# Block transposes of P and K in five instructions instead of eight, the last group's residual added by TensorE, and a new order in the last step

### What does this kernel compute?

```python
def reference(x, adj, bias, W_lang, W_grav, W_V, W_O, gate_logit, log_sigma):   # x: 128 x 64 x 512
    h = layernorm(x + einsum('bnf,nm->bmf', x, adj * adj) + bias)
    z_l, z_g, v = h @ W_lang.T, h @ W_grav.T, h @ W_V.T
    zn  = z_l / max(norm(z_l), EPS)
    A_l = max(zn @ zn.T, 0) * not_eye
    sq  = sum(z_g * z_g)
    d2  = max(sq + sq.T - 2 * z_g @ z_g.T, 0)
    A_g = exp(-d2 / (2 * exp(log_sigma) ** 2)) * not_eye
    K   = w_l * rownorm(A_l * adj) + (1 - w_l) * rownorm(A_g * adj)      # w_l = sigmoid(gate_logit)
    return layernorm(h + (K @ v) @ W_O.T)
```

### Which lines change?

`turn_p` and `turn_k` turn 32x32 blocks. Before, eight instructions moved the eight block positions of two 64-row halves, each over 32 rows. Now one instruction over all 128 rows turns every block within its own rows, which is final for the blocks on the diagonal, and four instructions over 32 rows write the crossed blocks after a wait for it. In the last group the tiles 2 and 3 no longer pass through `add_z`: a product with the identity puts h into the PSUM bank, the K product is added onto it, and statistics and normalisation read the bank. In the last step both K products of group 14 are issued ahead of the Gram product, the row transposes come behind projection 9, VectorE finishes group 14 before the diagonals, and GpSimd's and ScalarE's work on group 14 comes earlier.

```diff
--- before.py
+++ after.py
@@ -210,7 +210,9 @@
         sq_eps_done = sem("sq_eps_done")
         inv_ready = sem("inv_ready")
         floors_ready = sem("floors_ready")
+        p_own = sem("p_own")
         p_turned = sem("p_turned")
+        kt_own = sem("kt_own")
         rows_done = sem("rows_done")
         s2_done = sem("s2_done")
         x0_done = sem("x0_done")
@@ -420,6 +422,12 @@
                                         ident[:, :])
                 last.then_inc(rows_done, 1)
 
+            def residual(g, p):
+
+                pe.wait_ge(z_added, NP * g)
+                pe.wait_ge(x0_done, g + 1)
+                pe.matmul(z_bank(p)[:, :], ident[:, :], h_sb[g % 3][:, p, :], start=True, stop=False)
+
             def apply_k(g, h):
 
                 pe.wait_ge(kt_turned, g + 1)
@@ -437,7 +445,7 @@
                 for c in range(2):
                     for a in range(2):
                         last = pe.matmul(z_bank(2 * h + a)[half(c), :], KT[half(a), h, half(c)], u_sb[half(a), 2 * h + c, :],
-                                         start=True, stop=True, tile_position=(a * N, c * N))
+                                         start=g < NG - 1 or h == 0, stop=True, tile_position=(a * N, c * N))
                 last.then_inc(ku_done, 2)
 
             def step(g, tail=True):
@@ -556,18 +564,20 @@
             project(g, 2)
             project(g, 3)
             project(g, 4)
+            apply_k(g - 1, 0)
             project(g, 5)
             project(g, 6)
             project(g, 7)
-            apply_k(g - 1, 0)
+            apply_k(g - 1, 1)
             gram(g)
-            apply_k(g - 1, 1)
             project(g, 8)
+            project(g, 9)
             rows(g)
-            project(g, 9)
             project(g, 10)
             project(g, 11)
             apply_k(g, 0)
+            residual(g, 2)
+            residual(g, 3)
             apply_k(g, 1)
 
         @block.scalar
@@ -614,7 +624,8 @@
 
             def normalise_out(g, p):
                 act.wait_ge(z_scale, 2 * g + p // 2 + 1)
-                act.activation(h_sb[g % 3][:, p, :], h_sb[g % 3][:, p, :], ACT.Identity, scale=z_rs[:, p:p + 1],
+                src = z_bank(p)[:, :] if g == NG - 1 and p >= 2 else h_sb[g % 3][:, p, :]
+                act.activation(h_sb[g % 3][:, p, :], src, ACT.Identity, scale=z_rs[:, p:p + 1],
                                bias=z_nb[:, p:p + 1]).then_inc(o_ready, 1)
 
             def step(g, tail=True):
@@ -734,15 +745,15 @@
             evict(g, 6)
             evict(g, 7)
             copy_p(g)
+            normalise_out(g - 1, 0)
+            evict(g, 8)
+            normalise_out(g - 1, 1)
+            evict(g, 9)
+            normalise_out(g - 1, 2)
             exp_g(g)
-            evict(g, 8)
-            evict(g, 9)
+            normalise_out(g - 1, 3)
             evict(g, 10)
-            normalise_out(g - 1, 0)
             evict(g, 11)
-            normalise_out(g - 1, 1)
-            normalise_out(g - 1, 2)
-            normalise_out(g - 1, 3)
             normalise_out(g, 0)
             normalise_out(g, 1)
             normalise_out(g, 2)
@@ -808,13 +819,15 @@
 
                 dve.wait_ge(shift_done, g + 1)
                 B = N // 2
+                dve.transpose(P_turned[:, :, :], P_sb[:, :, :, :, :].rearrange("r h s c j -> r (h s c) j")).then_inc(
+                    p_own, 1)
+                dve.wait_ge(p_own, g + 1)
                 for a in range(2):
                     for i in range(2):
-                        for j in range(2):
-                            row, col = a * N + i * B, a * N + j * B
-                            last = dve.transpose(
-                                P_turned[col:col + B, :, i * B:(i + 1) * B],
-                                P_sb[row:row + B, :, :, :, j * B:(j + 1) * B].rearrange("r h s a j -> r (h s a) j"))
+                        row, col = a * N + i * B, a * N + (1 - i) * B
+                        last = dve.transpose(
+                            P_turned[col:col + B, :, i * B:(i + 1) * B],
+                            P_sb[row:row + B, :, :, :, (1 - i) * B:(2 - i) * B].rearrange("r h s c j -> r (h s c) j"))
                 last.then_inc(p_turned, 1)
 
             def add_p(g):
@@ -873,12 +886,13 @@
                     dve.wait_ge(ku_done, NP * g)
                 B = N // 2
                 K_t = KT[:, :, :].rearrange("r h (c j) -> r (h c) j", c=2)
+                dve.transpose(K_t, K_sb[:, :, :]).then_inc(kt_own, 1)
+                dve.wait_ge(kt_own, g + 1)
                 for a in range(2):
                     for i in range(2):
-                        for j in range(2):
-                            row, col = a * N + i * B, a * N + j * B
-                            last = dve.transpose(K_t[col:col + B, :, i * B:(i + 1) * B],
-                                                 K_sb[row:row + B, :, j * B:(j + 1) * B])
+                        row, col = a * N + i * B, a * N + (1 - i) * B
+                        last = dve.transpose(K_t[col:col + B, :, i * B:(i + 1) * B],
+                                             K_sb[row:row + B, :, (1 - i) * B:(2 - i) * B])
                 last.then_inc(kt_turned, 1)
 
             def add_z(g, p):
@@ -889,6 +903,10 @@
             def count_z(g, p):
                 dve.wait_ge(z_added, NP * g + p + 1)
                 dve.bn_stats(z_bn[:, p, :], h_sb[g % 3][:, p, :]).then_inc(z_counted, 1)
+
+            def count_last_z(g, p):
+                dve.wait_ge(ku_done, NP * g + NP)
+                dve.bn_stats(z_bn[:, p, :], z_bank(p)[:, :]).then_inc(z_counted, 1)
 
             def gather_z(g, h):
                 dve.wait_ge(z_counted, NP * g + 2 * h + 2)
@@ -1037,38 +1055,36 @@
             g = NG - 1
             double_lo(g)
             add_z(g - 1, 0)
+            add_z(g - 1, 1)
             count_z(g - 1, 0)
-            add_z(g - 1, 1)
             count_z(g - 1, 1)
+            gather_z(g - 1, 0)
+            add_z(g - 1, 2)
+            add_z(g - 1, 3)
+            count_z(g - 1, 2)
+            count_z(g - 1, 3)
+            gather_z(g - 1, 1)
             diagonals(g)
             shift(g)
-            add_z(g - 1, 2)
             turn_p(g)
             add_p(g)
             weigh(g)
             coefficients(g)
-            gather_z(g - 1, 0)
-            add_z(g - 1, 3)
             combine(g)
             turn_k(g)
-            count_z(g - 1, 2)
-            count_z(g - 1, 3)
             add_z(g, 0)
-            gather_z(g - 1, 1)
+            add_z(g, 1)
             count_z(g, 0)
-            add_z(g, 1)
             count_z(g, 1)
-            add_z(g, 2)
             gather_z(g, 0)
-            add_z(g, 3)
-            count_z(g, 2)
-            count_z(g, 3)
+            count_last_z(g, 2)
+            count_last_z(g, 3)
             gather_z(g, 1)
 
             dve.wait_ge(z_scale, 2 * g + 2)
             settle(dve)
             last_rows = h_sb[g % 3][:, NP - 1, :]
-            dve.tensor_scalar(last_rows, last_rows, z_rs[:, NP - 1:NP], z_nb[:, NP - 1:NP], ALU.mult,
+            dve.tensor_scalar(last_rows, z_bank(NP - 1)[:, :], z_rs[:, NP - 1:NP], z_nb[:, NP - 1:NP], ALU.mult,
                               ALU.add).then_inc(o_last_ready, 1)
 
         @block.gpsimd
@@ -1130,9 +1146,9 @@
             for g in range(1, NG - 1):
                 step(g)
             g = NG - 1
-            columns(g)
             scale_z(g - 1, 0)
             scale_z(g - 1, 1)
+            columns(g)
             scale_z(g, 0)
             scale_z(g, 1)
```

### What does the profiler show before the change?

How to read it: one execution, slowest core, us unless ns; L and a number is a source line. 1 busy time by engine, 2 the same in 40 slices (tenths; PEclk the granted TensorE clock), 3 DMA queues, 4 the chain that set the end, 5 groups by cost and what they waited for, 6 DMA issues and landing times.

```text
span 590.1 us, 10012 instructions
## 1 busy us (share of the span) xinstructions
PE 574.5 (97%) x3681; PEld 445.5 (75%) x3681; DVE 437.9 (74%) x1022; ACT 296.8 (50%) x516; POOL 140.5 (24%) x344
## 2 busy tenths in 40 slices
PE   8999999999999999999999999999999999999991
PEld 6887868687786868688686868778686868868770
DVE  4934796859689695959779586968968595977586
ACT  4644427365462636456372746546263644637323
POOL 0202103132321304132320313232130413222022
PEclk9999999999999999999999999999999999999997
DMA  8813030321313031131304022131304110100003
GB/s 287 203 31 71 1 72 19 84 60 54 72 72 72 24 112 29 53 90 56 72 37 107 19 83 61 54 72 72 72 19 113 32 55 18 54 1 37 37 0 142
DMA packets 20783, 38.67 MB, mean 66 GB/s; under 512 B 2176, under 2 KB 2176, under 8 KB 20736
## 3 DMA queue, kind: packets, MB, share of 16 engines
q1 hardware_dynamic: 20736, 38.05, 22.8%
HBM read 21.27 MB, written 16.78 MB: 64 GB/s over the span
## 4 chain that ended last, share of the span: by engine, by line
PE 93%; DVE 4%; issue 1%; DMA 1%; ACT 0%; POOL 0%; SPq 0%; POOLq 0%; DVEq 0%
PE ring L388 63%; PE bank_s L407 10%; PE bank_z L361 3%; PE bank_y L348 3%; PE bank_y L361 2%; PE bank_z L439 2%; PE bank_s L348 2%; PE bank_y L439 2%; PE ring L490 2%; PE ring L513 1%; DVE KT L880 1%; DVE z_bn L891 1%; DMA yT<-in_L_gnn_W_lang_dram 1%; DVE P_turned L815 1%; PE bank_y L419 1%
## 5 line engine op out<-in xcount | busy, mean ns | idle before, releaser
L576 ACT ACTIVATE yT<-ring 128x512 f32<-128x512 f32 x128 | 72.6, 593 | 138.0 <-PE ring L388 138.0
L388 PE MATMUL ring<-hT_hi,T_hi 128*128 128x512 f32 x320 | 127.5, 399 | 0.0
L388 PE MATMUL ring<-hT_hi,T_lo 128*128 128x512 f32 x320 | 124.8, 390 | 0.0
L388 PE MATMUL ring<-hT_lo,T_hi 128*128 128x512 f32 x288 | 112.4, 390 | 0.0
L388 PE MATMUL ring<-M_hi,hT_hi 128*128 128x512 f32 x256 | 102.7, 401 | 0.0
L388 PE MATMUL ring<-M_hi,hT_lo 128*128 128x512 f32 x256 | 100.2, 392 | 0.0
L388 PE MATMUL ring<-M_lo,hT_hi 128*128 128x512 f32 x256 | 99.7, 390 | 0.0
L780 DVE TENSOR_TENSOR hT_lo<-hT,hT_hi 128x512 fp32r<-128x512 f32 x64 | 42.3, 681 | 76.2 <-ACT hT L576 76.1
L388 PEld LDWEIGHTS ring<-hT_hi,T_hi 128*128 128x128 f32 x320 | 60.1, 188 | 23.9 <-issue 12.2
L585 ACT ACTIVATE h_sb<-h_sb,y_nb,y_rs 128x512 f32<-128x512 f32 x64 | 52.1, 815 | 50.1 <-POOL y_nb L1086 50.1
L1081 POOL TENSOR_SCALAR y_ve<-y_mv 128x2 f32<-128x2 f32 x32 | 7.6, 237 | 264.9 <-DVE y_mv L774 263.6
(11 more groups left out here) (135 smaller groups left out, 820.9 us busy)
## 6 DMA issues: line engine op xcount, KB each, us to landing
x_sb<-in_x_dram SPq DMA_DIRECT2D x32, 512.0 KB, 6.4
out_dram<-h_sb SPq DMA_DIRECT2D x60, 256.0 KB, 2.0
yT<-in_L_gnn_W_lang_dram SPq DMA_DIRECT2D x4, 256.0 KB, 3.2
yT<-in_L_gnn_W_grav_dram SPq DMA_DIRECT2D x1, 1024.0 KB, 7.6
h_sb<-in_L_gnn_W_V_dram SPq DMA_DIRECT2D x1, 1024.0 KB, 11.3
h_sb<-in_L_gnn_W_O_dram SPq DMA_DIRECT2D x1, 1024.0 KB, 12.7
out_dram<-h_sb SPq DMA_DIRECT2D x8, 128.0 KB, 2.4
bias_bc<-in_L_gnn_bias_dram SPq DMA_DIRECT2D x1, 256.0 KB, 8.4
```

The lines of the kernel that those rows point to most:

```text
L388: last = pe.matmul(ring[ring_of(g, k)][:, :], a, b, start=n == 0, stop=n == len(terms) - 1)
L576: return act.activation(dst, src, ACT.Copy, scale=scale)
```

### How long did it take before?

| | before |
|---|---|
| median of 3 runs | 592.41 us |
| the profiled execution, its span | 591.92 us, 590.1 us |
| granted TensorE clock, mean | 0.994 |
| busy: PE | 574.5 us (97%) |
| busy: VectorE | 437.9 us (74%) |
| busy: ScalarE | 296.8 us (50%) |
| busy: GpSimd | 140.5 us (24%) |
| chain that ended last | PE 93%, DVE 4%, issue 1%, DMA 1% |

### Faster or slower?

The kernel needs nearly the same time, 0.49% less.

| | before | after |
|---|---|---|
| median of 9 runs each | 591.5 us | 589.03 us |
| range | 590.91 to 593.02 | 587.78 to 589.8 |
| profiled execution, its span | 591.92, 590.1 us | 588.76, 587.0 us |
| busy: PE | 574.5 us | 576.0 us (98%) |
| busy: VectorE | 437.9 us | 409.8 us (70%) |

The medians are 2.5 us apart. The ratio (not that of the two medians) is 0.9951, 95% interval 0.994 to 0.9962, which makes about 2.9 us (591.5 x 0.0049, 2.2 to 3.5), and the two profiled spans differ by 3.1.

What follows compares the result with a forecast made beforehand. TensorE was taken to bound the kernel up to the last group, VectorE's chain behind that group's Gram product. Savings of 4.9 us, 1.0 for the later Gram product and 0.9 of losses gave -3.0: 589.4 us, range 588.2 to 591.2.

Steps and rivals of the forecast that it cites:

- The steady groups give nothing: Groups 0 to 14: TensorE bounds the kernel up to the last group, so their shorter transposes buy nothing.
- The transposes, 1.8 us: Behind the last group's Gram product: P's transposes take 1.0 us less than 3.57, K's 0.8 less than 2.52.
- The later Gram product, +1.0 us: Last group: both halves of group 14's K product stand ahead of the Gram product, which begins 1.0 us later.
- Group 14's work off VectorE's chain, and the last group's two additions: Behind the last Gram product: group 14's add_z 1.3 us, bn_stats 0.3, gathers 0.3, last group's add_z 1.2 less.
- Losses by the late row transposes and the late exp, 0.9 us: Last group: row transposes behind two projections, exp behind a late eviction and a normalisation; scheduling losses together 0.9 us.
- the two holds named: Last group: the late row transposes, at about 568.6, and the late exp may each hold VectorE 0.1 to 0.4 us.
- The identity products hide: Last group: identity products, estimated at 0.85 us each, fit under VectorE's add_z and bn_stats of the first two tiles.
- The feared way to the other side: Last group: 128-row transposes take four times 32-row ones, saving nothing; identity products delay the last K product 1 us: 592.2.

### Why was the prediction right, and which of its terms were not?

The change made the kernel 2.9 us faster by the ratio (0.9951, interval 0.994 to 0.9962), 2.5 by the medians (591.5 and 589.03 us) and 3.1 by the spans of the two profiled executions. The main cause is the shorter turning of P and K in the last group: put alone into the kernel before, it shortened the stretch from the end of the last Gram product to the end of the last bn_stats from 21.95 to 20.12 us, 1.8 us. Handing two additions to TensorE gives 1.0 in the traces (0.85 in the medians), and the new order 0.2. Together these are about the 3.1 us of the traces. In both profiled executions the granted clock was 1.00 until the last product had ended.

The account below goes along VectorE. Of the kernel before it uses these rows (start us, us):

```profile
564.13 0.43 DVE L803 TENSOR_TENSOR P_sb<-P_sb,sq 128x256 f32<-128x256 f32 x1
564.47 0.68 DVE L886 TENSOR_TENSOR h_sb<-bank_y,h_sb 128x512 f32<-128x512 f32 x1
...
572.75 0.17 DVE L855 TENSOR_TENSOR coef<-recs,mixw 128x8 f32<-128x8 f32 x1
...
573.14 0.69 DVE L886 TENSOR_TENSOR h_sb<-bank_y,h_sb 128x512 f32<-128x512 f32 x1
573.74 0.68 DVE L860 TENSOR_TENSOR XW<-X,coef 128x512 f32<-128x512 f32 x1
...
578.67 0.67 DVE L886 TENSOR_TENSOR h_sb<-bank_z,h_sb 128x512 f32<-128x512 f32 x1
```

and of the changed kernel, for the row transposes on TensorE and exp on ScalarE:

```profile
568.38 0.38 PE L421 MATMUL bank_y<-ident,inv_rep 128*128 128x128 f32 x2
```

```profile
569.77 0.50 ACT L623 ACTIVATE E_g<-S,inv_2s 128x256 f32<-128x256 f32 x1
```

- **The steady groups give nothing.** The forecast held that TensorE bounds them. VectorE became 23.8 us less busy between 65 and 520 us, and TensorE stayed busy for the full 455 us. Right.
- **The transposes, 1.8 us.** Forecast: one transpose over 128 rows costs what any 128x512 pass costs, 0.69 us. Measured: 0.695, and 0.447 for K's 128x256. With this part alone put into the kernel before, the stretch fell by 1.83 us and the median from 591.91 to 589.93. Right in mechanism and size, and the largest of the three parts of the change.
- **The later Gram product, +1.0 us.** It ended 0.94 later in the trace, 1.02 by its place. Right.
- **Group 14's work off VectorE's chain, and the last group's two additions.** Forecast: 3.1 us less, each piece taken out counting at about its own time. Measured: 2.2. This step failed. First, the two additions and a gather of group 14 that stood between the diagonals and K's weighting gave 1.20 together. From the shift (P_sb<-P_sb,sq) to P's turning it was 0.94 us and is 0.46 (564.13 to 565.07, 565.06 to 565.52), although the addition between them had taken 0.68; from the coefficients (coef) to the weighting (XW) it was 0.99 and is 0.27. An addition began 0.09 us before the instruction ahead of it had ended (564.47 against 564.56), and what now stands there begins 0.04 behind it (565.52 against 565.48). Second, group 14's two bn_stats, 1.29 us, gave 0.01 and not 0.3, because they had filled the wait for the last group's first K product: from K turned to the first addition it was 1.23 us and is 1.22. Third, from that addition to the end of the last bn_stats it was 5.24 and is 4.23, 1.01 less for two additions and a gather, where 1.2 and half of 0.3 had been counted: the last group's own first gather had hidden beside an addition, and the bn_stats now begin 0.32 us behind its start (579.18 to 579.50).
- **Losses by the late row transposes and the late exp, 0.9 us.** Wrong twice: the two holds named, 0.1 to 0.4 each, do not reach 0.9, and neither came. The row transposes ended at 568.76, and the sum (S) that VectorE needs besides them at 568.78; exp ended at 570.27, and its reader began at 570.45. From the start of that sum to its reader, which reads the row transposes too, it was 0.79 us (568.68 to 569.47) and is 0.80 (568.09 to 568.89). Both were close, neither held VectorE.
- **The identity products hide.** Estimated at 0.85 us each, they took 0.95 (1.91 for two). The last K product ended at 579.47, and VectorE had come free at 579.43. With the additions put back on VectorE the kernel took 589.88 us, 0.85 more. Right, with no room left.

The total came out (-3.0 forecast, -3.1 in the traces: 17.90 - 21.95 + 0.94) by luck, because two wrong terms, of 0.9 us each, cancelled. By the measured terms it is -1.8 - 2.2 + 0.9 = -3.1. The feared way to the other side, a 128-row transpose at four times the cost of a 32-row one, did not come: 0.695 us for 512 elements a row stands against 0.436 for 256.

One thing the forecast did not see stands close by. With the old transposes put back into the changed kernel it was not 1.8 but 3.5 us slower (592.49 us): TensorE then idled 3.01 us ahead of the last group's K product, the granted clock was 0.50 behind that, and the two K products with the identity products between them took 1.6 us longer. With transposes of the identity filling that gap the same kernel took 590.73 us. So the parts of the change are not additive: the transposes are worth 1.8 us of VectorE's time in either order, and with the new order and the identity products they also keep that gap short.

### What carries over to other kernels?

Where one engine drains at the end, do not count a removed instruction at its own time. Take the stretch between the two neighbours that stay, and ask what it will be when they stand next to each other: here additions of 0.68 and 0.69 us and a gather of 0.25 gave 1.20 together, and two bn_stats of 1.29 that only filled a wait gave 0.01. VectorE's block transposes went by the elements of a row and hardly by the number of rows (0.447 us for 128x256, 0.436 for 32x256), so put all rows into one instruction where the blocks stay in their rows. Work handed to TensorE behind an idle stretch should be priced at both clock levels, and the gap ahead of it looked at first.

### What did the hardware show that was not expected?

- The time of a block transpose follows the row's length and hardly the number of rows: 447 ns over 128 rows stand against 436 over 32, both with 256 elements a row. The changed kernel's groups on VectorE, each shape apart (busy us, mean ns of one | idle us):

```profile
L828 DVE STREAM_TRANSPOSE P_turned<-P_sb 32x256 f32<-32x256 f32 x64 | 27.9, 436 | 1.2
L894 DVE STREAM_TRANSPOSE KT<-K_sb 32x128 f32<-32x128 f32 x64 | 19.4, 303 | 1.2
L822 DVE STREAM_TRANSPOSE P_turned<-P_sb 128x512 f32<-128x512 f32 x16 | 11.1, 695 | 0.1
L889 DVE STREAM_TRANSPOSE KT<-K_sb 128x256 f32<-128x256 f32 x16 | 7.1, 447 | 0.5
```

  From 32x128 to 32x256 the time grows by 133 ns for 128 elements of a row, and from 128x256 to 128x512 by 248 for 256, so by estimate 170 to 200 ns of each instruction are fixed. The Trainium skill, "VectorE: DVE Perf Modes", section "The TRN2 errata — SBUF-src ops pay a fixed extra latency per instruction", tells of a fixed extra latency that one large tile pays once and many small tiles each time; these rows agree in having a fixed part.
- The granted clock was at 0.50 behind 3.01 us of idling on TensorE in the changed kernel with the old transposes, where one and the same K product took 1.98 us instead of 1.09; it stayed at 1.00 through idle stretches of 2.37 us (the kernel before) and 1.18 us (the changed kernel) in the profiled executions.
